# A key projection moved ahead of the last row scores of a batch, and the emptying of its PSUM bank moved from the head of a batch to the end of the one before

### What does this kernel compute?

```python
x = x + xattn0(layernorm(x), ctx, ctx)   # a0: causal (strict), no rope, heads of 8
x = x + ffn0(layernorm(x))               # f0: causal attention with rope, heads of 4, then 8 experts, top 2
x = x + xattn1(layernorm(x), ctx, ctx)   # a1: no mask, rope, biases, heads of 8
x = x + ffn1(layernorm(x))               # 8 experts with a capacity of 640, gelu

# an attention stage
q, k, v = heads(h @ Wq.T), heads(c @ Wk.T), heads(c @ Wv.T + bv)
p = softmax(mask(q @ k.T * scale))
o = (p @ v) @ Wo.T + bo
```

### What does the change do?

TensorE issues the key projection after `values(b, 2)`, before the last third of the second half's row scores (in a0 products S10 and S11 of 12, in a1 S13 to S15 of 16), and `kk` takes its place in the bank order there. So in a0 `kk` uses bank 1, S10 bank 2, S11 bank 0; in a1 `kk` uses bank 1, S13 bank 2, S14 bank 0, S15 bank 1. ScalarE's `high_keys` (a0) goes from the head of the next step to the end of this one. VectorE's `keys` goes to this step too: in a0 behind all maxima and `minus_max`, in a1 before the last three maxima. In a0's second step that place is ahead of `pick_maxima` and `split_biases`. GpSimd and the DMA queue keep their order.

```diff
# Layer: order of the banks
-        seq += [(f"S{n}", "w", "dve") for n in range(half, 2 * half)]
-        seq += [] if turned else [("kk", "k", "dve")]
+        cut = half + half * 2 // 3
+        seq += [(f"S{n}", "w", "dve") for n in range(half, cut)] + ([] if turned else [("kk", "k", "dve")])
+        seq += [(f"S{n}", "w", "dve") for n in range(cut, 2 * half)]
# ScalarE, step
-                if f and L.stacked and not L.rope:
-                    high_keys(f)
                 if f:
                     empty_xT(f)
...
                     for p in range(4, 8):
                         exps(b, p)
+                if at.g and L.stacked and not L.rope:
+                    high_keys(at.g)
# VectorE, step
-                if f and L.stacked:
-                    keys(f)
                 if m:
                     empty_q(m, 0)
...
                 if m:
-                    maxima(m, half + half // 2, 2 * half)
+                    maxima(m, half + half // 2, half + half * 2 // 3)
+                if g and L.late:
+                    keys(g)
+                if m:
+                    maxima(m, half + half * 2 // 3, 2 * half)
                     minus_max(m)
+                if g and L.stacked and not L.late:
+                    keys(g)
                 if L.name == "a0" and f and f.first():
 
                     pick_maxima(dve)
# TensorE, step
                     values(b, 2)
+                if at.g and L.stacked:
+                    project_keys(at)
                 some_rows(1, 2, 3)
                 if b:
                     values(b, 3)
-                if at.g and L.stacked:
-                    project_keys(at)
```

### Where does the old version spend its time?

One profiled execution on the slowest core, in us unless ns is written; L12 is line 12 of the kernel. 1 busy time (PEld: TensorE's weight loads), 2 busy tenths in 40 slices (PEclk: granted clock), 3 DMA queues, 4 the chain that ended last, 5 costly groups with the idle time before them and its releaser, 6 DMA issues.

```text
span 900.5 us, 16440 instructions
## 1 busy us (share of the span) xinstructions
PE 651.0 (72%) x5505; PEld 440.9 (49%) x5506; DVE 512.8 (57%) x1336; ACT 344.2 (38%) x608; POOL 388.2 (43%) x598
## 2 busy tenths in 40 slices
PE   1688898855888898554887823788888866199970
PEld 0466666534666666342444412345555535166640
DVE  4776666715877876466333343788887735601113
ACT  1155445432466556312433310155545541043320
POOL 4255545334444543334777723233322001467771
PEclk9999999975799999855999975599999985589995
DMA  6533223800000000010111235322332001011115
GB/s 196 106 72 64 56 51 80 297 1 1 1 2 2 0 1 1 1 47 19 48 49 46 49 104 134 64 51 54 68 65 45 8 1 47 21 44 43 47 45 153
DMA packets 45952, 49.19 MB, mean 55 GB/s; under 512 B 7956, under 2 KB 38500, under 8 KB 44286
## 3 DMA queue, kind: packets, MB, share of 16 engines
q1 hardware_dynamic: 40766, 38.86, 17.8%
q0 software_dynamic: 5120, 9.46, 4.0%
HBM read 34.39 MB, written 14.42 MB: 54 GB/s over the span
## 4 chain that ended last, share of the span: by engine, by line
PE 49%; DVE 21%; issue 10%; DMA 6%; POOL 6%; ACT 4%; SPq 3%; POOLq 0%; DVEq 0%; ACTq 0%
PE OT L1723 7%; DVE row_max L1188 6%; PE W L1669 6%; PE ST L1952 3%; PE ST L1700 3%; PE ST L1908 3%; PE W L1647 2%; ACT PT L926 2%; PE W L1672 2%; PE OT L1963 2%; PE W L1963 2%; POOL PT L689 1%; PE W L1612 1%; PE ST L1852 1%; DMA k_parts<-k_part 1%
## 5 line engine op out<-in xcount | busy, mean ns | idle before, releaser
L1188 DVE TENSOR_REDUCE row_max<-W 128x4 f32<-128x512 f32 (+1 forms) x320 | 205.3, 684 | 67.7 <-PE W L1672 46.2
L1669 PE MATMUL W<-KS,QS 96*128 96x256 bf16 (+1 forms) x768 | 136.2, 271 | 22.4 <-DVE o_tok L1218 6.9
L926 ACT ACTIVATE PT<-ST,exp_shift 128x768 f32<-128x768 f32 x128 | 110.1, 898 | 48.3 <-PE ST L1702 48.3
L1669 PEld LDWEIGHTS W<-KS,QS 96*128 96x128 bf16 x768 | 72.7, 102 | 65.8 <-issue 14.7
L1723 PE MATMUL OT<-PT,VA 128*32 128x256 f32 (+1 forms) x1536 | 89.3, 350 | 13.8 <-POOL PT L691 7.3
L1700 PE MATMUL ST<-QS,KS 128*128 128x256 bf16 x384 | 85.7, 283 | 7.5 <-DVE QS L1207 5.8
L1672 PE MATMUL W<-const_b 128*128 128x128 bf16 x512 | 86.4, 229 | 0.0
L926 ACT ACTIVATE PT<-ST 128x1024 f32<-128x1024 f32 x64 | 62.9, 1022 | 35.7 <-PE ST L1704 35.5
L1723 PEld LDWEIGHTS OT<-PT,VA 128*32 128x32 f32 x1536 | 40.3, 109 | 50.1 <-POOL PT L691 11.2
L689 POOL TENSOR_SCALAR_AFFINE_SELECT PT<-PT 128x508 f32<-128x508 f32 x64 | 41.3, 645 | 46.2 <-ACT PT L926 46.1
L694 POOL TENSOR_SCALAR_AFFINE_SELECT PT<-PT 128x512 f32<-128x512 f32 x64 | 40.6, 641 | 43.4 <-ACT PT L926 42.3
(11 more groups left out here) (236 smaller groups left out, 1291.1 us busy)
## 6 DMA issues: line engine op xcount, KB each, us to landing
KS<-k_parts SPq DMA_DIRECT2D x96, 128.0 KB, 3.6
w_sb<-block_out SPq DMA_DIRECT2D x16, 256.0 KB, 4.0
k_parts<-k_part SPq DMA_DIRECT2D x96, 32.0 KB, 1.9
ctxT<-in_ctx SPq DMA_DIRECT2D x16, 128.0 KB, 3.2
w_sb<-in_L_ffn_w SPq DMA_DIRECT2D x2, 1024.0 KB, 6.9
cf_sb<-in_L_ffn_c_fc SPq DMA_DIRECT2D x1, 2048.0 KB, 15.4
token_rows<-tokens SPq DMA_DIRECT2D x8, 256.0 KB, 2.3
block_out<-zero_row SPq DMA_DIRECT2D x1, 2048.0 KB, 9.0
```

Source lines behind the costliest of these rows:

```text
L926: act.activation(PT[p % 4][:, :, 0:L.cols], ST[p % 2][:, :, 0:L.cols], ACT.Exp, bias=exp_shift[:] if L.causal else 0.0, scale=L.scale).the ...
L1188: dve.tensor_reduce(row_max[:, i, h:h + k], bank[:, 0:k * t].rearrange("p (h t) -> p h t", t=t), AX.X, ALU.max).then_inc(s["w_dve"], 1)
L1669: last = pe.matmul(bank[:, j * t:(j + 1) * t], QS[m.par][0:MROW, h // L.per_group, i * P:(i + 1) * P], KS[L.slot(m)][0:MROW, h, 0:t], star ...
```

### What were the times without the change?

| what | value |
|---|---|
| median of three runs | 899.41 us |
| the profiled execution's own time | 902.34 us |
| its span | 900.5 us |
| PE busy (matmul) | 651.0 us, 72% |
| DVE busy | 512.8 us, 57% |
| ACT busy | 344.2 us, 38% |
| POOL busy | 388.2 us, 43% |
| window 60 to 100 us (stage a0): PE, DVE busy, granted clock | 35.72, 27.89, 0.91 |
| window 640 to 680 us (stage a1): PE, DVE busy, granted clock | 35.40, 33.77, 1.00 |
| in the chain of waits, stores of the first batch's key parts | 22.05 to 26.23 us |

### What was expected?

It took a serial chain to bound a0's batch ends, VectorE being as busy as TensorE in a1. Filling +6.7, a0 ends -4.5, the step before -0.4 and a1 +0.8 gave +2.6 us: 902.0 us, between 898.8 and 904.8 us.

### Did it help?

About level: a run takes 0.29% more time than it did.

The changed kernel takes 902.81 us (median of 19 runs, 898.16 to 905.06) and the kernel before 899.79 us (19 runs, 897.41 to 902.26): ratio 1.0029, 95% interval 1.0018 to 1.0040. It is slower by some 3 us.

What follows compares the result with a forecast made beforehand.

Steps and rivals of the forecast that it cites:

- The filling's loss: Filling of a0: 8.4 us of VectorE work falls behind the second key subtraction; copy and row scores move by 6.7 us.
- a gain of 0.4 us at the step before the five steady ones: a0, step before the five full batch ends: the earlier key projection saves some 0.4 us.
- The gain in the steady batches of a0: Five full a0 batch ends: query parts start near 101.05 instead of 101.94 us, 0.9 us each, 4.5 us.
- the turning of x out of the way: a0 batch end: turning x needs only S11's bank and is done by the time the key subtraction ends, 101.0 us.
- The loss in a1: a1 batch ends: VectorE waits for the 1.1 us projection; query copy 0.1 to 0.2 us later, about 0.8 us over five.
- The whole: Whole kernel: +2.6 us, to 902.0 us; chance of slower by over 0.2%: 0.63.
- The strongest way to the other side: Steady a0 batches gain 1.7 us each, a1 0.5 us a batch; about 896 us; faster by over 0.2%: 0.15.

Runs made afterwards that it cites:

- second traces of both kernels: Traces from running both kernels once more, unaltered: changed kernel 902.21 us median, span 901.0 us; kernel before, a run of 900.87 us, span 899.0 us.
- the second comparison: Changed kernel once more, unaltered, 10 runs, against the kernel before, 26 runs: 902.21 against 900.46 us, ratio 1.0026 (1.0009 to 1.0043).

### Why was the prediction right, and where its terms were off?

The main cause of the measured outcome (3.0 us slower, ratio 1.0029) is the order of VectorE's work in the filling of a0's pipeline (its first steps, in which not every part has a batch yet). The second batch's key subtraction can't start before about 26.5 us: the scalar copy ahead of it overwrites the tile of key parts, so it waits until the first batch's stores have landed (the last of them took 4.18 us, to 26.23 us, in the first trace of the kernel before). In that wait VectorE used to set constant rows and split the biases, 8.4 us of work that nothing needed yet. The change puts the subtraction ahead of them: VectorE then idled 8.18 us and did that work from 26.90 to 34.75 us, with the first copy of queries behind it. With that order alone put into the kernel before it took 906.85 us instead of 900.46 us; with that order alone taken out of the changed kernel it took 894.30 us instead of 902.21 us. The Trainium skill, page "TensorE: Matmul & The Clock Gate", section "Architectural detail: the array is 16× 32×32, not 1× 128×128", says that VectorE's queue is strictly first in, first out. The trace agrees: no instruction behind the waiting subtraction starts in those 8.18 us.

- The filling's loss, forecast as 6.7 us less a gain of 0.4 us at the step before the five steady ones, so 6.3 us: right. The first copy of queries came 6.58 us later in the second traces of both kernels (35.32 against 28.74 us), the first copy of the shift rows (the 32-partition copy that opens a batch) 6.50 us later, and the whole kernel lost 6.4 us by this order alone; taken out of the changed kernel it gave back 7.9 us. The size varies from one execution to the next, with 5.6 to 8.3 us at the first copy of the shift rows over four traces with this order. The 0.4 us of gain inside it was not seen: with the old order put back the first copy of the shift rows came at 43.54 us, and in the kernel before at 43.34 and 43.49 us.
- The gain in the steady batches of a0, forecast as 0.9 us at each of five ends: right in mechanism and a little too large. At a full clock a batch went from 19.77 to 19.00 us, 0.77 us, and 3.88 us over five. Its two parts were split wrongly. The subtraction was forecast to end 0.26 us earlier (101.0 instead of 101.26 us) and came 0.53 us earlier; the turning of x out of the way was to give another 0.63 us and gave 0.23 us. That second part was read from a trace whose clock stood at 0.66 at the head of this batch, where turning x took 0.61 us in the chain of waits; at full clock it took 0.44 us. And the eight query transposes got longer in that chain, from 0.46 to 0.66 us: before, they began while x was still being turned, and now they stand alone behind the subtraction (0.61 against 0.65 us in the timelines).
- The loss in a1, forecast as 0.1 to 0.2 us at each of five ends, 0.8 us in all: this term was wrong in size. A batch went from 20.45 to 20.48 us and the last of those with a projection from 18.79 to 18.98 us, 0.3 us in all. In the second traces the first batch hides that (20.25 and 19.88 us), but it varied from 19.78 to 20.34 us over seven traces of kernels with and without the change in a1. With a1 left as before the kernel took 902.90 us, the same as 902.21 us within what these runs can tell. What was forecast there happened (VectorE waits 0.97 us for the projection), but it took the place of idle time that VectorE had before: 0.24 us ahead of the last maxima and 0.74 us ahead of the copy of queries, which now follow without a wait.
- The whole, forecast as +2.6 us: +3.0 us in the first 19 runs and +1.8 us in the second comparison (902.21 against 900.46 us). By stage, in the second traces, +6.50 - 3.88 - 0.34 - 0.06 - 0.22 = +2.0 us. That the sum is so near is in part luck: the gain in a0 was put 0.6 us too large and the loss in a1 0.5 us too large, and the two cancel. The -0.34 and -0.22 us fall where nothing was changed, and the stretch between a0 and a1 alone differs by 2.6 us between two executions of the changed kernel (403.43 and 405.99 us).
- The strongest way to the other side, that the steady batches gain the whole projection, copy and subtraction of 1.7 us each, did not come about, since the key subtraction stays behind the last maxima on VectorE and the query parts still wait for its bank: 0.58 us of TensorE's wait is left there.

### What carries over to other kernels?

In a pipeline that is written out step by step, an instruction moved to the end of the step before also moves in the filling steps, where the wait in front of it can be far longer than in the steady state: look at every one-off piece of work that stands behind its new place. Here a gain of 3.9 us in the steady state was eaten by 6.4 us in one filling step, and with the two pieces of VectorE work in their old order the change is 6.2 us faster than the kernel before (3.3 to 7.6 us by the interval of the ratio).

Before a term is taken from one trace, see whether that trace is like other executions: two first traces put this change 4.2 us ahead, while the medians put it 3.0 us behind. The lower clock at the batch heads accounts for 1.7 us of that (a0 from first to sixth copy in 100.05 us in the first trace of the kernel before, 98.35 us in its second). Another 2.6 us lie between a0 and a1 of the changed kernel (403.43 us in its first trace, 405.99 us in its second), where the change touches nothing.

### What did the runs show of the hardware that had not been expected?

In the filling of a0 TensorE ran at little more than half its rate for a while, though the granted clock of the windows stands at 1.00, the upper level (2.4 GHz). TensorE's timeline of the kernel with the change in a0 only, where one 128-column product stands within each pair of rows:

```profile
45.18 0.42 PE L1674 MATMUL W<-KS,QS 96*128 96x256 bf16 x1
...
45.50 0.42 PE L1674 MATMUL W<-KS,QS 96*128 96x256 bf16 x1
...
46.81 0.28 PE L1674 MATMUL W<-KS,QS 96*128 96x256 bf16 x1
...
46.99 0.27 PE L1674 MATMUL W<-KS,QS 96*128 96x256 bf16 x1
```

```profile
44.00:46.00 2.00, 2.00 (x19) 1.85 (x17) 1.27 (x2) 0.16 (x1) 0.00 (x0) 1.00 0.37 94
```

The starts of such a pair lie 0.32 us apart in the first two rows and 0.18 us apart in the last two. The DMA queues do not go with it: their share is 0.37 in the window above, 0.97 from 40 to 42 us with products as slow, and 0.97 from 36 to 38 us in the first trace of the kernel before, where they are fast.

The slower rate is there before the longer pause that the change makes. In every trace the first work behind the wait for the key stores, from 27 to 28 us on, has it already: the eight query transposes take 1.06 to 1.09 us there, and 0.61 to 0.65 us at full rate. It ends at 33.2 us in the first trace of the kernel before, at 33.8 us with the order put back, at 38.9 and 40.3 us in the two traces of the changed kernel, at 41.5 us with the order alone changed and at 46.1 us with the change in a0 only. In the last four TensorE stands idle for some 6 us in between (6.64 us in the first trace of the changed kernel), so the longer pause and the later end go together; that the one makes the other was not tried. The first copies of the shift rows stand in the same order in these four, at 49.10, 49.84, 51.29 and 51.64 us. But the key subtraction also started up to 0.9 us later in some of them, and with the order alone changed the granted clock fell to 0.59 and 0.50 from 48 to 52 us, so no share of the difference can be given to the slower stretch by itself.

A second, separate effect: in one execution of the kernel before the granted clock was 0.66 to 0.69 at the heads of four a0 batches and a batch between them took 20.35 us; in another it was 1.00 and the batch took 19.77 us, with the same instructions and with the same 1.04 us of idle time of TensorE ahead of those heads in both. What sets off the one or the other stays open.
